# Attention of a language-model block: groups of two whole batches, or four batches by query halves

### Which function is being tuned?

```python
h = weight[x] + (lora_A[x] @ lora_B) * scale
q, k, v = split_heads(layernorm(h) @ Wattn + battn)
rel = tril(t - s)
att = einsum("bhtd,bhsd->bhts", q, k) / sqrt(16) + einsum("bhtd,tsd->bhts", q, embk[rel])
att = softmax(where(s <= t, att, -inf))
y = einsum("bhts,bhsd->bhtd", att, v) + einsum("bhts,tsd->bhtd", att, embv[rel])
h = h + y @ Wproj + bproj
logits = layernorm(h) @ W_in.T + b_in          # 8 trees of depth 7
h = h + (silu(logits) * path_taken(logits > 0)) @ W_out.T
```

### What was edited?

A group is now four batches and one half of their query positions: kind A holds positions 0 to 127, which see only the first half of the keys, and kind B positions 128 to 255. There are eight such groups, A and B in turn, each with 64 pairs of head and batch. A weight load of a relative term serves 64 columns. A step fills a whole PSUM bank of four tiles: four pairs of kind A or two of kind B, so that a group has 16 or 32 steps. One maximum per pair replaces the three per pair that were then combined. Keys are loaded in pieces, the query and key arrays in DRAM are laid out by halves, and the order in which relative keys, relative values and tail stand between the steps is new. The tail's DMAs are issued by GpSimd, the regrouped arrays have channels outermost, and the stores of the relative values are four of whole quarters, where they were sixteen. The weights of the trees are split in place, and their rounding moves behind the last group.

The core of the diff (lines that the section on the kernel before prints are left out in part):

```diff
-SPAN = T + P
-BLOCK = 8
-JC = 16
-QT = T // 4
+XB = 4
+XS = XB * H
+JC = 8
+QT = P // 4
+A_STEPS, B_STEPS = XS // 4, XS // 2
...
-        att = [sb2(f"att{n}", [P, BH, SPAN]) for n in range(2)]
-        q_stack = [sb2(f"q_stack{n}", [KS + 1, BH, T], BF16) for n in range(2)]
-        k_stack = sb2("k_stack", [KS, BH, T], BF16)
+        att = [sb2("att_a", [P, XS, 1, P]), sb2("att_b", [P, XS, 2, P])]
+        q_stack = [sb2(f"q_stack{n}", [KS + 1, XS, P], BF16) for n in range(2)]
+        k_stack = sb2("k_stack", [KS, 2, XS // 2 * P], BF16)
...
+        STEPS = (A_STEPS, B_STEPS)
+        XP = (4, 2)
+        BLOCK_STEPS = (A_STEPS // 4, B_STEPS // 4)
+        Y2_AT = ({2 + k: (8 * k, 8 * k + 8) for k in range(4)}, {3 + k: (4 * k, 4 * k + 4) for k in range(8)})
+        Y2_COPY_AT = ((3, 4, 5, 6), (5, 7, 9, 11))
+        A_ORDER = [(4 * q + c, 0) for c in range(4) for q in range(4)]
+        B_ORDER = [(4 * q + c, j) for c in range(4) for q in range(4) for j in range(2)]
+        ORDER = (A_ORDER, B_ORDER)
+        USES = (len(A_ORDER), len(B_ORDER))
+        USE_ENDS = (0, 2, 4, 7, 10, 13, 16, 19, 23, 26, 29, 32)
+        A_AT = ({4 + n: range(*USE_ENDS[n:n + 2]) for n in range(len(USE_ENDS) - 1)}, {6 + n: range(n, n + 1) for n in range(16)})
+        BACK_AT = (((11, 1), (12, 0)), ((20, 1), (21, 1)))
+        YT_AT = (((13, 0), (13, 1)), ((23, 1), (24, 1)))
+        PROJ_AT = (((14, 1), (14, 1), (15, 1), (15, 1)), ((25, 1), (26, 1), (27, 1), (28, 1)))
...
+        COPIES = ([0 if s in (1, 13) else 1 for s in range(A_STEPS)],
+                  [0 if s in (2, 22, 24, 26, 28) else 1 for s in range(B_STEPS)])
+        EVACS = ([0] * 16, [1 if k % 3 == 2 else 0 for k in range(32)])
+        FIRST_EVACS = [k % 2 for k in range(16)]
...
-            def tail(g):
+            def tail(g, half, par):
+                pool.wait_ge(y1_copied, 4 * (g + 1))
+                apart(pool, pool_waited)
+                for q in range(4):
+                    dst = y1_d[bass.ds(g, 1)].rearrange("o d (a q) t -> q (o d) a t", q=4)[q]
+                    pool.dma_start(dst, y1s[32 * q:32 * q + HD, :, :]).then_inc(y1_stored, 16)
+                pool.wait_ge(y1_stored, 64 * (g + 1))
+                apart(pool, pool_waited)
+                need(pool, h2_stored, 16 * g)
+                apart(pool, pool_waited)
+                pool.dma_start(y1c[:], y1_d[bass.ds(g, 1)].rearrange("o (m e) h t -> (o e h) m t", m=CM)).then_inc(yc_loaded, 16)
+                pool.wait_ge(y2_copied, 4 * (g + 1))
+                apart(pool, pool_waited)
+                for q in range(4):
+                    dst = y2_d[bass.ds(g, 1)].rearrange("o d h (b t) -> (o d) (h b) t", b=XB)[:, :, q * QT:(q + 1) * QT]
+                    pool.dma_start(dst, y2s[32 * q:32 * q + HD, :, :]).then_inc(y2_stored, 16)
+                pool.wait_ge(y2_stored, 64 * (g + 1))
+                apart(pool, pool_waited)
+                pool.dma_start(y2c[:], y2_d[bass.ds(g, 1)].rearrange("o (m e) h t -> (o e h) m t", m=CM)).then_inc(yc_loaded, 16)
                 pool.wait_ge(yc_loaded, 32 * (g + 1))
                 nc.gpsimd.tensor_tensor(y1c[:], y1c[:], y2c[:], ALU.add).then_inc(y_summed, 1)
+                pool.wait_ge(y_back, 2 * (g + 1))
+                apart(pool, pool_waited)
+                pool.dma_start(hin, half_rows(h_d, half, par)).then_inc(h_loaded, 16)
                 pool.wait_ge(h_loaded, 16 * (g + 1))
                 for a in range(2):
                     pool.wait_ge(proj_ready, 2 * g + a + 1)
                     rows_a = slice(2 * a, 2 * a + 2)
                     nc.gpsimd.tensor_tensor(hin[:, rows_a], hin[:, rows_a], yn[:, rows_a], ALU.add).then_inc(h2_ready, 1)
+                pool.wait_ge(h2_ready, 2 * (g + 1))
+                apart(pool, pool_waited)
+                pool.dma_start(half_rows(h2_d, half, par), hin).then_inc(h2_stored, 16)
+            groups(pool, lambda: None, tail, tail)
...
+            def maxima(g, half, par, s):
+                n = step_no(half, par, s)
+                dve.wait_ge(scores_ready, n + 1)
+                nc.vector.tensor_reduce(neg_max[:, s * XP[par]:(s + 1) * XP[par]],
+                                        ps[:, 2 + s % 2, :].rearrange("p (x s) -> p x s", x=XP[par]),
+                                        AX.X, ALU.max, negate=True).then_inc(max_ready, 1)
...
+            def exps(g, half, par, s):
+                n = step_no(half, par, s)
+                act.wait_ge(max_ready, n + 1)
+                need(act, pt_full, n - 1)
+                sc, pr = ps[:, 2 + s % 2, :], probs[s % 2]
+                width = 4 * P // XP[par]
+                for i in range(XP[par]):
+                    x = s * XP[par] + i
+                    cols = slice(i * width, (i + 1) * width)
+                    ins = nc.scalar.activation(pr[:, cols], sc[:, cols], ACT.Exp, bias=neg_max[:, x:x + 1],
+                                               accum_out=sums[par][:, x // XB, x % XB:x % XB + 1])
+                ins.then_inc(exp_done, 1)
...
-                if first(g):
-                    need(pe, att2_by_dve if k % 2 else att2_copied, (k - 4) // 2 + 1)
-                else:
-                    pe.wait_ge(att2_copied, att2_copies(g) + k)
-                for j in range(JC):
-                    col = A_ORDER[k] * JC + j
-                    u = col if col < T else col - T
-                    t = col if col < T else col - P
-                    ins = nc.tensor.matmul(ps[:, a_bank(g, k), j * BH:(j + 1) * BH], r_stack[:, T - 1 - u:T - 1 - u + P],
+                if not first(g):
+                    for sem, count in evacuated(g, half, par, max(k - 2, -1)):
+                        need(pe, sem, count)
+                elif k >= 4:
+                    for sem, count in evacuated(g, half, par, k - 4):
+                        need(pe, sem, count)
+                n, j = ORDER[par][k]
+                for i in range(JC):
+                    t = n * JC + i
+                    u = t + P * par - P * j
+                    ins = nc.tensor.matmul(ps[:, a_bank(g, k), i * XS:(i + 1) * XS], r_stack[:, T - 1 - u:T - 1 - u + P],
                                            q_stack[par][:, :, t], start=True, stop=True)
                 ins.then_inc(att2_full, 1)
...
+            def scores(g, half, par, s):
+                if par == 0 and s % (A_STEPS // 2) == 0:
+                    pe.wait_ge(k_loaded[s // (A_STEPS // 2)], K_ALL * half + K_FIRST)
+                if par == 1 and s % (B_STEPS // 4) == 0:
+                    e = s // (B_STEPS // 4)
+                    pe.wait_ge(k_loaded[e % 2], K_ALL * half + K_FIRST + K_NEXT * (e // 2 + 1))
+                if s == 0:
+                    for sem, count in evacuated(g, half, par, USES[par] - 1):
+                        need(pe, sem, count)
+                need(pe, exp_done, step_no(half, par, s) - 1)
+                bank = ps[:, 2 + s % 2, :]
+                for i in range(XP[par]):
+                    x = s * XP[par] + i
+                    for j in range(1 + par):
+                        at = (i * (1 + par) + j) * P
+                        nc.tensor.matmul(bank[:, at:at + P], att[par][:, x, j, :], ident[:],
+                                         start=(i == 0 and j == 0), stop=False, is_transpose=True, skip_group_check=True)
+                for i in range(XP[par]):
+                    x = s * XP[par] + i
+                    if par == 0:
+                        xl = x % (XS // 2)
+                        k = k_stack[:, x // (XS // 2), xl * P:(xl + 1) * P]
+                        out = bank[:, i * P:(i + 1) * P]
+                    else:
+                        xl = x % (XS // 4)
+                        k = k_stack[:, x // (XS // 4) % 2, :].rearrange("k (j x s) -> k j x s", j=2, s=P)[:, :, xl, :]
+                        out = bank[:, i * T:(i + 1) * T].rearrange("p (j s) -> p j s", j=2)
+                    ins = nc.tensor.matmul(out, q_stack[par][0:KS, x, :], k, start=False, stop=(i == XP[par] - 1),
+                                           skip_group_check=True)
+                ins.then_inc(scores_ready, 1)
...
-            def relative_values(g, par, j0, j1):
-                for n in range(j0, j1):
-                    c, j = n // JC, n % JC
+            def relative_values(g, half, par, n0, n1):
+                for n in range(n0, n1):
+                    c, i = n // JC, n % JC
                     if n == 0:
-                        for e in range(2):
-                            pe.wait_ge(pt_copied[e], COPIES.count(e) * (g + 1))
+                        for sem, count in copied(half, par, STEPS[par] - 1):
+                            need(pe, sem, count)
                         need(pe, proj_ready, 2 * g)
-                    elif j == 0:
+                    elif i == 0:
                         pe.wait_ge(y2_copied, 4 * g + c - (1 if last(g) else 0))
-                    for q in range(4):
```

(204 more changed lines are left out.)

306 lines of the change are left out of this document (126 added, 180 removed).

### What did one profiled run look like?

One profiled execution on the slowest core, in us unless ns is written; L12 is line 12 of the kernel. 1 busy time (PEld: TensorE's weight loads), 2 busy tenths in 40 slices (PEclk: granted clock), 3 DMA queues, 4 the chain that ended last, 5 costly groups with the idle time before them and its releaser, 6 DMA issues.

```text
span 1296.1 us, 38979 instructions
## 1 busy us (share of the span) xinstructions
PE 1171.0 (90%) x15584; PEld 1008.9 (78%) x15584; DVE 724.2 (56%) x1540; ACT 656.7 (51%) x1768; POOL 114.1 (9%) x112
## 2 busy tenths in 40 slices
PE   3899799899998998998999899669999999999998
PEld 2677788788887887887887787557888878878887
DVE  3899444446445454454463455646576665765764
ACT  1466466656556465465564564615254453443542
POOL 6762000001000000010010000100000000000000
PEclk9999677999999999999999999888999999999999
DMA  4676830512533235035224331622101011011000
GB/s 159 176 222 223 230 66 26 108 19 75 125 75 92 53 91 123 13 81 125 57 61 101 75 72 22 213 41 64 45 6 33 2 32 32 0 32 32 0 17 17
DMA packets 118171, 98.41 MB, mean 76 GB/s; under 512 B 41704, under 2 KB 110208, under 8 KB 117632
## 3 DMA queue, kind: packets, MB, share of 16 engines
q1 hardware_dynamic: 115056, 91.63, 27.3%
q0 software_dynamic: 2816, 4.41, 1.5%
q10 hardware_dynamic: 144, 0.13, 0.0%
HBM read 58.31 MB, written 37.75 MB: 74 GB/s over the span
## 4 chain that ended last, share of the span: by engine, by line
PE 44%; issue 38%; DVE 6%; DMA 4%; ACT 4%; POOL 3%; SPq 1%; DVEq 0%; ACTq 0%; POOLq 0%
PE ps L1281 13%; PE ps L1262 12%; PE ps L1100 5%; PE ps L1115 2%; PE ps L1272 2%; PE ps L1127 2%; PE ps L1165 2%; DMA y1c<-h_d 1%; POOL y1c L561 1%; PE ps L1145 1%; SPq L448 1%; PE ps L1183 1%; DVE xn L204 1%; POOL y1c L566 1%; PE ps L1027 1%
## 5 line engine op out<-in xcount | busy, mean ns | idle before, releaser
L866 DVE TENSOR_REDUCE neg_max<-ps 128x3 f32<-128x384 f32 x256 | 142.5, 557 | 197.9 <-PE ps L1119 197.5
L1100 PE MATMUL ps<-q_stack,r_stack 97*128 97x32 bf16 x3072 | 205.4, 235 | 14.7 <-ACT att L646 8.1
L1100 PEld LDWEIGHTS ps<-q_stack,r_stack 97*128 97x128 bf16 x3072 | 186.9, 116 | 24.1 <-ACT att L646 11.7
L646 ACT ACTIVATE att<-ps 128x512 f32<-128x512 f32 x180 | 108.2, 601 | 167.7 <-PE ps L1100 166.7
L1115 PE MATMUL ps<-ident,att 128*128 128x128 f32 x768 | 141.3, 296 | 20.8 <-ACT probs L656 13.3
L1281 PE MATMUL ps<-wo_hi,m_hi 128*128 128x256 f32 x512 | 153.8, 300 | 0.0
L737 ACT ACTIVATE acts<-ps,small 128x512 f32<-128x512 f32 x128 | 81.4, 685 | 127.6 <-DVE dec L953 126.4
L1281 PE MATMUL ps<-wo_lo,m_hi 128*128 128x256 f32 x512 | 144.8, 283 | 0.0
L1281 PE MATMUL ps<-wo_hi,m_lo 128*128 128x256 f32 x512 | 144.8, 283 | 0.0
L873 DVE COPY att<-ps 128x384 f32<-128x384 f32 x168 | 93.6, 557 | 85.7 <-PE ps L1127 85.7
L1127 PE MATMUL ps<-ident,probs 128*128 128x128 f32 x768 | 137.5, 290 | 2.3 <-ACT probs L656 2.3
(11 more groups left out here) (114 smaller groups left out, 2115.5 us busy)
## 6 DMA issues: line engine op xcount, KB each, us to landing
qk_d<-parts SPq DMA_DIRECT2D x32, 384.0 KB, 3.0
q_stack<-qk_d SPq DMA_DIRECT2D x48, 256.0 KB, 5.5
k_stack<-qk_d SPq DMA_DIRECT2D x96, 128.0 KB, 4.1
h_d<-h_new SPq DMA_DIRECT2D x8, 512.0 KB, 3.5
v_d<-v_out SPq DMA_DIRECT2D x8, 512.0 KB, 4.9
v_in<-v_d SPq DMA_DIRECT2D x8, 512.0 KB, 7.7
y_d<-y1s SPq DMA_DIRECT2D x32, 128.0 KB, 3.7
y_d<-y2s SPq DMA_DIRECT2D x128, 32.0 KB, 1.8
```

The lines of the kernel that those rows point to most:

```text
L646: nc.scalar.activation(att[par][:, :, n * JC:(n + 1) * JC], ps[:, a_bank(g, k), :].rearrange("p (j x) -> p x j", x=BH), ACT.Copy).then_inc ...
L866: nc.vector.tensor_reduce(neg_max[:, x, :], ps[:, 2 + x % 2, 0:SPAN].rearrange("p (n s) -> p n s", n=3), AX.X, ALU.max, negate=True).then_ ...
L1100: ins = nc.tensor.matmul(ps[:, a_bank(g, k), j * BH:(j + 1) * BH], r_stack[:, T - 1 - u:T - 1 - u + P], q_stack[par][:, :, t], start=True, ...
```

### How long did it take before?

| | before |
|---|---|
| median of three runs | 1290.48 us (1288.25 to 1300.72) |
| the profiled execution's own time, and its span | 1297.91 us, 1296.1 us |
| TensorE matmuls, share of the span | 1171.0 us, 90% |
| VectorE, ScalarE, GpSimd | 56%, 51%, 9% |
| relative key matmuls (line 1100) | 205.4 us busy, 3072 records |
| chain that ended last | PE 44%, issue 38%, DVE 6%, DMA 4%, ACT 4% |
| mean granted clock of TensorE | 0.953 |

### Faster or slower?

Faster: a run takes 3.5% less time than it did.

The kernel after takes 1247.99 us (median of four runs, 1238.86 to 1256.8), the kernel before in the same runs 1291.39 us: a ratio of 0.965, with a 95% interval of 0.956 to 0.974. It is faster by 3.5%, and lies 33 us above the upper end of the predicted range.

What follows compares the result with a forecast made beforehand. TensorE was taken as the limit, its relative matmuls set by weight loads and issue. About 150 us saved, against 45 us of costs, was taken as 145 us net: 1,145 us, range 1,100 to 1,215.

Steps and rivals of the forecast that it cites:

- This step: Relative key and value matmuls: half as many with 64 columns save 89 us and 61 us, together about 150 us.
- The term of the sum: Relative terms: 1,536 key matmuls fewer at 58 ns and 3,072 value records fewer at 20 ns, about 150 us.
- The costs set against it: Attention steps and tails: longer round trips and a late tail cost 45 of the 150 us.
- the round trips of steps without relative work: Some 15 steps per pair of groups: four tiles lengthen scores-to-transposes waits by 0.4 us each, 25 us in all.
- a tail that arrives late: Tail through GpSimd: at 2 to 3 us per DMA it arrives some 3 us late a group, 20 us in all.
- The other side: Tail on GpSimd: stores of about 8 us hold TensorE some 23 us in seven tails, about 1,305 us; chance slower 0.08.
- The shorter opening: Start of the attention: the opening block's overhead was to give back little; no separate size given.
- the clock, which the prediction took to stay high: TensorE's clock: staying high, it was to give back little; no separate size given.

### Why was the prediction wrong: faster as forecast, but by 43 us and not by 145?

**The main cause.** The change halves the matmuls of the relative key and value terms and doubles their columns from 32 to 64, and the prediction took 150 us for that, on the reading that weights and issue set their pace and hardly the columns. This step failed: it brought next to nothing. A block of relative keys took 0.92 us before (16 matmuls of 32 columns) and 0.88 us after (8 of 64), and the value blocks 1.30 and 1.28 us; for the keys 89 us were forecast, and their busy time fell by 7.7 us (205.4 to 197.7). Their columns lie scattered in SBUF, 256 bytes to 1.5 KB apart, and each costs TensorE about 1.7 ns for the keys (110 ns for 64). With the 64 key columns side by side, and the same weights, eight matmuls took 0.23 us in place of 0.88, and the kernel 1150.9 us in place of 1248.0; with the value columns side by side too it took 1120.5 us. That the change was faster at all, as forecast, came from other things, told below: the direction was luck as far as this step goes.

**The kernel before said so already.** Its opening runs 384 of these key matmuls at a granted clock of 0.50, which is the level of 1.2 GHz. Its chain of waits shows them (start us, us, what), and a row of the stretch the clock (the third number from the end):

```profile
145.30 22.39 PE ps L1100 x384
```

```profile
145.30:167.69 22.39, 22.37 (x384) 22.21 (x384) 7.61 (x11) 7.18 (x12) 0.00 (x0) 0.50 0.92 229
```

Its timeline at the full clock, and three transposes in a short stretch at 0.50:

```profile
468.15 0.27 PE L1119 MATMUL ps<-k_stack,q_stack 96*128 96x256 bf16 x1
468.26 1.09 PE L1100 MATMUL ps<-q_stack,r_stack 97*128 97x32 bf16 x16
469.17 0.51 PE L1127 MATMUL ps<-ident,probs 128*128 128x128 f32 x3
469.51 0.49 PE L1115 MATMUL ps<-ident,att 128*128 128x128 f32 x3
469.84 0.22 PE L1117 MATMUL ps<-k_stack,q_stack 96*128 96x128 bf16 x1
...
478.07 0.85 PE L1115 MATMUL ps<-ident,att 128*128 128x128 f32 x3
478.71 0.31 PE L1117 MATMUL ps<-k_stack,q_stack 96*128 96x128 bf16 x1
```

The opening has 58 ns a key matmul, nearly the same as at full clock (0.91 us for 16), while the three score transposes went from 0.33 to 0.64 us with the clock. So TensorE's clock did not set the pace of the key matmuls. And the product of queries and keys beside them streamed 256 columns that lie in a row in 0.11 us. The Trainium skill has a mechanism that fits, on the page "Advanced Engine Details and Errata", section "Memory Cachelines": SBUF has lines of 16 bytes, and accesses that each go to a different line pay a penalty. The traces agree that scattered columns cost more (29, 59 and 110 ns for 64 key columns 2, 8 and 256 bytes apart). Counted in such lines the keys fit one price of 1.7 to 1.8 ns a line, an estimate: 64 columns 8 bytes apart lie in 32 lines (59 ns), 32 columns 512 bytes apart in 32 (58 ns), 64 columns 256 bytes apart in 64 (110 ns). The values do not fit by lines alone: at 16 and at 512 bytes every column has a line of its own, and a block took 1.04 and 1.28 us. The section also says that at least two hits on a line are needed to absorb the latency; with the key columns 8 bytes apart, where two share a line, the block still took 0.47 us against 0.23, so two were not enough here.

**The idea is worth more in another layout, but not 150 us.** With both terms' columns side by side in both kernels, the one before took 1236.5 us and the one after 1120.5: 116 us apart. Some 48 us of that are the pace of the two terms (an estimate: 3,072 key matmuls at 26 ns and 6,144 value records at 10.8 ns against 1,536 at 29 and 3,072 at 17.5), and 35 us are TensorE's wait for the tail's addition, 44.6 against 9.5. The term of the sum had the count right; it priced the matmul, where the columns that it reads had the price.

**The costs set against it.** The sum took 25 us for the round trips of steps without relative work and 20 us for a tail that arrives late, and then 145 us net, which no row carried: 150 less 45 are 105. Neither cost came. TensorE's longest waits for ScalarE's exponentials are 13.8 us in the body of the attention, where they were 13.3, and idle time there fell by 34 us in all. The largest part was the tail: TensorE's wait for its addition fell from 17.0 to 1.4 us. Leaving the trip of the relative values through DRAM out altogether took 28 us from the kernel before and 6 to 10 us from the one after, so by this difference about half of the 43 us gained is this wait, with what followed from it. In the kernel before more than half of that came with the clock: without the trip the body had 12.7 us less idle time and 17.1 us less busy time for the same matmuls, at a mean clock of 0.98 in place of 0.95. The wait fell by the place of the tail in the order of work more than by a faster trip: from the first store of a group's relative values to the addition it takes 13.7 us now (434.92 to 448.65) and took 15.4 (456.8 to 472.24), but TensorE comes for the sum 22 us after the store, where it came after about 16.

**The other side, that GpSimd holds the tail up,** did not come: a store of 1,024 pieces took 0.77 us of GpSimd, where the prediction had 2 to 3 us as its case and about 8 us as its worst (8.8 by its own rate, 1.1 us for 128 pieces).

**What stays open.** The other half of the gain was not taken apart. The traces have the relative values' waits in the body down from 10.9 us to none, and 10 us less of busy time. The shorter opening (128 key matmuls for 384) gave 2 us at most, as ScalarE's first exponential starts at 170.0 us, where it was 171.9. Against it stands the clock, which the prediction took to stay high: its mean over the body fell from 0.95 to 0.89. No run changed the clock alone, but the four runs of the kernel after differ by it: 1238.9 us at a mean of 0.946, 1245.5 at 0.938, 1250.4 at 0.928, 1256.8 at 0.919. Continued to the 0.953 of the kernel before, that is about 1,235 us, so the clock took back some 13 us, as an estimate. Why it fell stays open.

### What carries over to other kernels?

Before a batch of more columns per weight load is priced, look at how the columns lie: a scattered moving operand (the columns that stream past the weights) can set the pace by itself, and then fewer matmuls with as many columns in all save next to nothing. The test is in the trace: take the same block at both levels of the clock, and compare its time per column with a matmul whose columns lie in a row. Laying the operand out with the columns side by side came to up to 127 us here (1248.0 to 1120.5, without the cost of making that layout), three times what the change itself brought.

### What was not expected of the hardware?

- 64 bfloat16 key columns cost a matmul 29 ns side by side, 59 ns at 8 bytes and 110 ns at 256 bytes; the last hardly changes with the granted clock (128 such matmuls took 14.40 us at 0.50, 112 ns each). The price is graded, not a step at one distance.
- With columns side by side, matmuls with a new 97x128 bfloat16 weight each follow one another at 26 ns (32 columns) and 29 ns (64 columns): the load of the weights is nowhere near a limit of 58 ns.
- A DMA of GpSimd with 1,024 pieces of 128 bytes occupied it for 0.77 us, one with 16 pieces for 0.51 us, while the gather of 128 rows took 1.1 us.
